# The third stage of a three-part transformer layer: rounds unrolled, work spread over the engines anew

**Profiler page.** One profiled execution on the slowest core, in us unless ns is written; L12 is line 12 of the kernel. 1 busy time (PEld: TensorE's weight loads), 2 busy tenths in 40 slices (PEclk: granted clock), 3 DMA queues, 4 the chain that ended last, 5 costly groups with the idle time before them and its releaser, 6 DMA issues.

```text
span 2742.7 us, 35299 instructions
## 1 busy us (share of the span) xinstructions
PE 2149.9 (78%) x11230; PEld 1426.8 (52%) x11230; DVE 1530.1 (56%) x2281; ACT 1263.8 (46%) x2296; POOL 693.5 (25%) x745
## 2 busy tenths in 40 slices
PE   4437777749999999999999999999999554436881
PEld 2225656526565565655656556565565333235881
DVE  3877676556565665656656466564655367740004
ACT  1236666526565565655656556565565300001220
POOL 1223343323122231222312223122231100003223
PEclk8769999869999999999999999999999876657996
DMA  1000000010010100101001010010100200006882
GB/s 52 0 1 0 0 0 0 0 50 25 25 50 25 47 27 25 50 25 47 28 25 50 25 48 26 25 50 25 49 26 25 80 0 0 0 13 241 299 292 85
DMA packets 75131, 127.51 MB, mean 46 GB/s; under 512 B 7521, under 2 KB 59361, under 8 KB 69217
## 3 DMA queue, kind: packets, MB, share of 16 engines
q1 hardware_dynamic: 66944, 71.65, 8.3%
q0 software_dynamic: 8160, 55.54, 5.7%
HBM read 116.95 MB, written 10.22 MB: 46 GB/s over the span
## 4 chain that ended last, share of the span: by engine, by line
PE 49%; issue 19%; DVE 16%; ACT 8%; DMA 3%; POOL 2%; SPq 1%; DVEq 1%; POOLq 0%; ACTq 0%
PE ps L1347 13%; PE ps L1320 11%; PE ps L1295 8%; PE ps L1398 4%; ACT prob_a L623 3%; PE ps L1510 3%; ACT q_dup L693 3%; DVE q_dup L944 3%; DMA ys<-sorted_y 2%; DVE k_st L954 2%; DVE nmax L921 2%; PE ps L1407 2%; DVE nmax_a L862 2%; PE ps L1258 2%; PE ps L1239 2%
## 5 line engine op out<-in xcount | busy, mean ns | idle before, releaser
L498 POOL TENSOR_SCALAR prob<-prob,rinv 128x1536 f32<-128x1536 f32 x256 | 396.2, 1548 | 1169.1 <-DVE rinv L926 1169.1
L1320 PE MATMUL ps<-k_st,q_dup 128*128 128x512 f32 x1536 | 465.8, 422 | 62.7 <-DVE k_st L954 51.6
L921 DVE TENSOR_REDUCE nmax<-ps 128x1 f32<-128x1536 f32 x256 | 448.0, 1750 | 74.4 <-PE ps L1320 58.3
L674 ACT ACTIVATE prob<-ps,nmax 128x1536 f32<-128x1536 f32 x256 | 394.8, 1542 | 204.7 <-DVE nmax L921 204.7
L1347 PEld LDWEIGHTS ps<-ident,prob 128*128 128x128 f32 x3072 | 362.3, 141 | 188.4 <-issue 100.5
L1347 PE MATMUL ps<-ident,prob 128*128 128x128 f32 x3072 | 445.4, 277 | 10.4 <-ACT probT L685 8.3
L685 ACT ACTIVATE probT<-ps 128x512 f32<-128x512 f32 x512 | 288.5, 595 | 316.3 <-PE ps L1347 316.3
L1398 PE MATMUL ps<-probT,v_b 128*64 128x512 f32 x1536 | 343.8, 597 | 0.3 <-DVE probT L936 0.3
L936 DVE COPY probT<-ps 128x512 f32<-128x512 f32 x256 | 177.0, 692 | 280.4 <-PE ps L1347 280.4
L1320 PEld LDWEIGHTS ps<-k_st,q_dup 128*128 128x128 f32 x1536 | 261.4, 190 | 136.3 <-DVE k_st L954 69.0
L944 DVE SCALAR_TENSOR_TENSOR q_dup<-ps,q_dup 64x512 fp32r<-64x512 f32 x128 | 88.1, 688 | 245.4 <-ACT q_dup L693 242.4
(11 more groups left out here) (195 smaller groups left out, 2906.6 us busy)
## 6 DMA issues: line engine op xcount, KB each, us to landing
memT<-in_ctxT SPq DMA_DIRECT2D x32, 1024.0 KB, 5.6
wq_s<-in_b_wq SPq DMA_DIRECT2D x32, 128.0 KB, 2.1
wk_s<-in_b_wk SPq DMA_DIRECT2D x32, 128.0 KB, 2.3
wm_s<-in_b_wm SPq DMA_DIRECT2D x32, 128.0 KB, 2.5
wv_s<-in_b_wv SPq DMA_DIRECT2D x32, 128.0 KB, 5.5
wo_s<-in_b_wo SPq DMA_DIRECT2D x32, 128.0 KB, 2.0
sorted_y<-zeros SPq DMA_DIRECT2D x1, 2944.0 KB, 11.1
ys<-sorted_y SPq DMA_DIRECT2D x23, 128.0 KB, 2.9
```

The lines of the kernel that those rows point to most:

```text
L498: g.tensor_scalar(prob[:, u % NPROB, :], prob[:, u % NPROB, :], rinv[:, u:u + 1], 1.0, ALU.mult, ALU.mult)\
L674: a.activation(prob[:, u % NPROB, :], ps[:, 3 * (u % 2):3 * (u % 2) + 3, :], ACT.Exp, bias=nmax[:, u:u + 1], accum_out=rsum[:, u:u + 1]).t ...
L921: v.tensor_reduce(nmax[:, u:u + 1], ps[:, 3 * (u % 2):3 * (u % 2) + 3, :] .rearrange("p a n -> p (a n)"), AX, ALU.max, negate=True).then_i ...
L1320: last = pe.matmul(ps[:, 3 * (u % 2) + c, :], q_dup[:, h, part, qt * P:(qt + 1) * P], k_st2[:, h, c * 512:(c + 1) * 512], start=part == 0, ...
```

**Old kernel.**

| what | us |
| --- | --- |
| median of 3 runs | 2748.79 |
| the profiled execution's own time | 2744.55 |
| its span in the trace | 2742.7 |
| TensorE busy (matmuls) | 2149.9 |
| VectorE busy | 1530.1 |
| ScalarE busy | 1263.8 |
| GpSimd busy | 693.5 |

**Task.**

```python
def _mha(x, Wqkv, bqkv, Wo, bo):
    S, B, _ = x.shape
    hd = D // H
    qkv = x @ Wqkv.T + bqkv
    ...
    scores = jnp.einsum('bhqd,bhkd->bhqk', q, k) * (1.0 / np.sqrt(hd))
    att = jax.nn.softmax(scores, axis=-1)
    o = jnp.einsum('bhqk,bhkd->bhqd', att, v)
    o = o.transpose(2, 0, 1, 3).reshape(S, B, D)
    return o @ Wo.T + bo
...
    logits = xf @ Wg.T
    idx = jnp.argmax(logits, axis=-1)
...
y = _layer_norm(x + _mha(x, Wqkv, bqkv, Wo, bo), g1, be1)
z = _layer_norm(y + _moe(y, Wg, W1, b1, W2, b2), g2, be2)
...
x = x + _L0_ffn_ref(_layernorm(x, axis=-1), ...)
```

**Modification.** The four rounds are unrolled, with an order of work written for each engine. The layer norms of all four rounds come first, with buffers of their own for each round. TensorE adds the bias of Q, K and V with a matmul of ones against a row of biases, split in two float32r parts, and ScalarE copies the projection out of PSUM. The product of weights and values is one instruction for each query row (four before), and the sum over the four keys is two additions of halves in place of one reduction. GpSimd computes the fourth query row: its score product, its weighted values and its two additions. The scores of the next round stand ahead of the norm of the round before. The norm's scale and shift are fused into its two passes, written straight to y, and the argmax is done once for all 16 tiles. The lines added, at their core (the functions they replace are printed above):

```diff
+        def weigh_c(eng, p, s):
+            return eng.tensor_tensor(prod[:, s, :, :].rearrange("p k (h d) -> p k h d", h=HC),
+                                     qkv[:, p, :, 2 * D:3 * D].rearrange("p k (h d) -> p k h d", h=HC),
+                                     sc[:, p, s, :, :].unsqueeze(3).broadcast_to([P, B, HC, DC]), ALU.mult)
+        def add_halves(eng, s):
+            return eng.tensor_tensor(prod[:, s, 0:2, :], prod[:, s, 0:2, :], prod[:, s, 2:4, :], ALU.add)
+        def add_rest(eng, p, s):
+            return eng.tensor_tensor(o_c[:, p % 2, s, :], prod[:, s, 0, :], prod[:, s, 1, :], ALU.add)
...
+                def score_prod_pool(p):
+                    s = B - 1
+                    g.wait_ge(c_qkv, 6 * p + B)
+                    if p > 0:
+                        g.wait_ge(c_o_pool, p)
+                    g.tensor_tensor(prod[:, s, :, :], qkv[:, p, :, D:2 * D],
+                                    qkv[:, p, s, 0:D].unsqueeze(1).broadcast_to([P, B, D]), ALU.mult).then_inc(c_prod_pool, 1)
+                def weigh_pool(p):
+                    s = B - 1
+                    g.wait_ge(c_qkv, 6 * p + 6)
+                    g.wait_ge(c_att, p + 1)
+                    weigh_c(g, p, s).then_inc(c_av_pool, 1)
+                    g.wait_ge(c_av_pool, p + 1)
+                    add_halves(g, s).then_inc(c_half_pool, 1)
+                    if p >= 2:
+                        g.wait_ge(c_otr, KT * (p - 1))
+                    g.wait_ge(c_half_pool, p + 1)
+                    add_rest(g, p, s).then_inc(c_o_pool, 1)
+                for n in range(TPB):
+                    power(n)
+                for p in range(TPB):
+                    score_prod_pool(p)
+                    if p > 0:
+                        power(TPB + p - 1)
+                    weigh_pool(p)
+                power(2 * TPB - 1)
...
+                def qkv_out(n):
+                    for t in range(B):
+                        a.wait_ge(c_qkv_ps, n * 6 + t + 1)
+                        a.activation(qkv[:, n, t, 0:2 * D], ps[:, t, :], ACT.Copy).then_inc(c_qkv, 1)
+                    for j in range(2):
+                        a.wait_ge(c_qkv_ps, n * 6 + B + j + 1)
+                        a.activation(qkv[:, n, 2 * j:2 * j + 2, 2 * D:3 * D],
+                                     ps[:, 4 + j, :].rearrange("p (t n) -> p t n", n=D), ACT.Copy).then_inc(c_qkv, 1)
+                def exp_c(p):
+                    a.wait_ge(c_exp_in, p + 1)
+                    a.activation(sc[:, p, :, :, :], sc[:, p, :, :, :], ACT.Exp, scale=DC ** -0.5).then_inc(c_exp, 1)
...
                 uT_out(0)
+                qkv_out(0)
                 uT_out(1)
+                qkv_out(1)
+                uT_out(2)
+                exp_c(0)
+                oT_c_out(0)
+                exp_c(1)
+                qkv_out(2)
+                uT_out(3)
+                yT_out(0)
+                oT_c_out(1)
+                exp_c(2)
+                qkv_out(3)
+                yT_out(1)
+                oT_c_out(2)
+                exp_c(3)
+                yT_out(2)
+                oT_c_out(3)
+                yT_out(3)
...
+                v.tensor_copy(bq_r[0:1, :], bqkv[0:1, :]).then_inc(c_setup, 1)
+                v.wait_ge(c_setup, 3)
+                v.tensor_tensor(bq_r[32:33, :], bqkv[32:33, :], cast(bq_r[0:1, :]), ALU.subtract).then_inc(c_setup, 1)
...
+                def score_prod(p, s):
+                    v.tensor_tensor(prod[:, s, :, :], qkv[:, p, :, D:2 * D],
+                                    qkv[:, p, s, 0:D].unsqueeze(1).broadcast_to([P, B, D]), ALU.mult).then_inc(c_prod, 1)
+                def score_sum(p, s):
+                    if s < B - 1:
+                        v.wait_ge(c_prod, p * (B - 1) + s + 1)
+                    else:
+                        v.wait_ge(c_prod_pool, p + 1)
+                    v.tensor_reduce(sc[:, p, s, :, :], prod[:, s, :, :].rearrange("p k (h d) -> p k h d", h=HC),
+                                    AX, ALU.add).then_inc(c_sc, 1)
+                def scores_c(p):
+                    v.wait_ge(c_qkv, 6 * p + B)
+                    if p > 0:
+                        v.wait_ge(c_o, (B - 1) * p)
+                    score_prod(p, 0)
+                    score_prod(p, 1)
+                    score_sum(p, 0)
+                    score_prod(p, 2)
+                    score_sum(p, 1)
+                    score_sum(p, 2)
+                    score_sum(p, 3)
...
+                def weigh_all(p):
+                    v.wait_ge(c_qkv, 6 * p + 6)
+                    v.wait_ge(c_att, p + 1)
+                    n = (B - 1) * p
+                    if p >= 2:
+                        v.wait_ge(c_otr, KT * (p - 1))
+                    weigh_c(v, p, 0).then_inc(c_av, 1)
+                    weigh_c(v, p, 1).then_inc(c_av, 1)
+                    v.wait_ge(c_av, n + 1)
+                    add_halves(v, 0).then_inc(c_half, 1)
+                    weigh_c(v, p, 2).then_inc(c_av, 1)
+                    v.wait_ge(c_half, n + 1)
+                    add_rest(v, p, 0).then_inc(c_o, 1)
+                    v.wait_ge(c_av, n + 2)
+                    add_halves(v, 1).then_inc(c_half, 1)
+                    v.wait_ge(c_av, n + 3)
+                    add_halves(v, 2).then_inc(c_half, 1)
...
+                def out_c(p):
+                    y = tiles(y_sb)[:, p, :, :]
+                    v.wait_ge(c_proj, p + 1)
+                    v.wait_ge(c_res, p + 1)
+                    v.tensor_tensor(y, y, ps[:, 6:8, :].rearrange("p a n -> p (a n)")
+                                    .rearrange("p (t n) -> p t n", n=D), ALU.add).then_inc(c_sumr, 1)
+                    v.wait_ge(c_sumr, p + 1)
+                    moments(TPB + p, lambda t: tiles(y_sb)[:, p, t, :])
                     for t in range(B):
+                        yt = tiles(y_sb)[:, p, t, :]
+                        last = v.scalar_tensor_tensor(yt, yt, mv_c[:, TPB + p, t, 0:1], g1[:, :], ALU.subtract, ALU.mult)
+                    last.then_inc(c_cen, 1)
+                    v.wait_ge(c_rstd, TPB + p + 1)
+                    v.wait_ge(c_cen, p + 1)
                     for t in range(B):
+                        yt = tiles(y_sb)[:, p, t, :]
+                        last = v.scalar_tensor_tensor(yt, yt, rstd_c[:, TPB + p, t:t + 1], be1[:, :], ALU.mult, ALU.add)
+                    last.then_inc(c_y, 1)
...
+                moments(0, x_tiles(0))
+                moments(1, x_tiles(1))
                 norm(0)
+                moments(2, x_tiles(2))
                 norm(1)
+                moments(3, x_tiles(3))
+                for n in range(TPB):
+                    if n >= 2:
+                        norm(n)
+                    residual(n)
+                for p in range(TPB):
+                    scores_c(p)
+                    if p > 0:
+                        out_c(p - 1)
+                    softmax_c(p)
+                    weigh_all(p)
+                out_c(TPB - 1)
+                v.wait_ge(c_lg_out, TPB)
...
+                v.tensor_reduce(lgm[:, :], lg[:, :, :], AX, ALU.max).then_inc(c_arg, 1)
...
+                        pe.matmul(ps[:, t, :], ones_r[:, :], bq_r[:, 0:2 * D], start=True, stop=False)
+                        for k in range(KT):
+                            last = pe.matmul(ps[:, t, :], uT[:, k, t * P:(t + 1) * P], wqkv_c[:, k, 0:2 * D],
+                                             start=False, stop=k == KT - 1)
+                        last.then_inc(c_qkv_ps, 1)
...
+                turn_u(0)
                 qkv_of(0)
+                turn_u(1)
                 qkv_of(1)
+                turn_u(2)
+                project_o(0)
+                qkv_of(2)
+                pe.wait_ge(c_sumr, 1)
+                turn_u(3)
+                logits(0)
+                project_o(1)
+                qkv_of(3)
+                logits(1)
+                project_o(2)
+                logits(2)
+                project_o(3)
+                logits(3)
```

More of the change, by code:

```diff
@@ L179, in build @@
         rank = sb("rank", [P, E], ctx=ctx_c)
-        uT = sb("uT", [P, KT, S], ctx=ctx_c)
[L181 to L188, removed]
+        bq_r = sb("bq_r", [64, 3 * D], F32R, ctx=ctx_c)
+        ones_r = sb("ones_r", [64, P], F32R, ctx=ctx_c)
+        stats_c = sb("stats_c", [P, 2, B, 6], ctx=ctx_c)
+        mv_c = sb("mv_c", [P, 2 * TPB, B, 2], ctx=ctx_c)
+        ve_c = sb("ve_c", [P, 2 * TPB, B], ctx=ctx_c)
+        rstd_c = sb("rstd_c", [P, 2 * TPB, B], ctx=ctx_c)
+        xn_c = sb("xn_c", [P, TPB, B, D], ctx=ctx_c)
+        uT = sb("uT", [P, KT, S], ctx=ctx_c)
+        qkv = sb("qkv", [P, TPB, B, 3 * D], ctx=ctx_c)
+        prod = sb("prod", [P, B, B, D], ctx=ctx_c)
+        sc = sb("sc", [P, TPB, B, B, HC], ctx=ctx_c)
+        scm = sb("scm", [P, TPB, B, HC], ctx=ctx_c)
+        scs = sb("scs", [P, TPB, B, HC], ctx=ctx_c)
+        o_c = sb("o_c", [P, 2, B, D], ctx=ctx_c)
         oT_c = sb("oT_c", [P, KT, S], ctx=ctx_c)
```

(130 more changed lines are left out.)

142 lines of the change are left out of this document (33 added, 109 removed).

**Forecast.** VectorE was taken to set the third stage's pace, alternating with TensorE; overlapped, 56 us of start, three rounds of 29.5 and a tail of 25 give 169 us, 86 less than 255: 2664 us, range 2648 to 2688.

**Outcome.** Faster: a run takes 3.4% less time than it did.

The changed kernel takes 2655.68 us (median of 4 runs, 2652.81 to 2659.51) against 2749.60 us (median of 4): a ratio of 0.9657, 95% interval 0.9639 to 0.9676, or 94 us less. The profiled execution has a span of 2651.5 us (2742.7 before).

A forecast was written before the change was run, and what follows sets the result against it.

The forecast's parts named there:

- The start, up to the first weighted sum: Third stage: 56 us until the first weighted row sum, as ScalarE queues the first exponential behind two QKV projections and a transposition.
- The three rounds: Third stage after the first weighted sum: three rounds of 29.5 us, VectorE and TensorE each needing about 30 and overlapping.
- The tail behind the last weighted sum: End of the third stage: 25 us, from output projection 8, norm 8, logits 6 and argmax 2.
- The stage as a whole: Third stage: 169 us, 86 less than 255, on the path that sets the end.
- VectorE's work in a round: Third stage: 28 us of VectorE per round, where a steady round before had VectorE busy for 42.
- The step that failed: GpSimd's row in the third stage: about 5 to 8 us behind the softmax, against VectorE's 7 to 8, hence hidden.
- the longer of the two prices taken for a product on GpSimd: GpSimd's row: each product of 1024 elements was priced at 2.4 to 4.5 us; the longer is 4.5.
- The additions of 512 and of 256 elements: VectorE's weighted sum for three rows: half adds of about 0.7 and 0.4 us, after products of about 1.2.
- The forecast's list of what VectorE loses in a round: QKV copy-out with bias, strided sums and products (replaced), one score product, y copy, one norm pass, three argmax chains.
- TensorE was forecast to keep its 28 us a round: Third stage: TensorE keeps 28 us per round and gains about 2.6 us of bias matmuls.
- The strongest way to slower: GpSimd's 4.5 us products hold VectorE up through shared memory access: some 70 us a round, 2775 us; slower given 0.04.
- The stage after this one: Stage following the third: nothing of it starts earlier, so the 86 us saved lie on the path setting the end.

**Why the prediction was right in its sum, and where a step missed.**

The kernel became 94 us faster; forecast were 85, at 2664 us in a range of 2648 to 2688, and measured 2655.7. The main cause is that the path through VectorE in the third stage became shorter on two sides at once: its work fell from 168.8 to 130.1 us, and its idle time from 86.6 to 35.9. Runs took this apart. With the rounds in turn again on all engines, and all operations of the changed kernel kept, it takes 2680.9 us, so the overlap of rounds is worth 26 to 27 us. In the kernel before, leaving out the counting instruction behind each of VectorE's waits, with its rounds unrolled, gives 17 us, and not one arithmetic operation less. There, the weighted sum by one product and two additions gives 13 us. The stage differs by 26.6, 18.6 and 14.5 us in these three runs, some 60 of its 89.6; they start from two kernels, so that adding them is an estimate. Of the other 30 us one part was run: with the QKV copies back on VectorE, their bias still added by TensorE, the stage is 7.3 us longer. The rest was not run and is only argued from rows: the bias added in that copy-out (the two together took VectorE 14.1 us in the stage before), one argmax in place of four, and a norm in two passes.

- The start, up to the first weighted sum, was forecast as 56 us, because ScalarE's queue puts the first exponential behind two QKV projections and a transposition. Measured: 58.4 us, of which VectorE waits 12.5 for that exponential. The mechanism is right. With the QKV copies taken off ScalarE the wait was still 11.1 us, because the third round's transposed rows, ready only behind the second QKV projection, stand ahead of it as well.
- The three rounds, each from one round's weighted sum to the next, were forecast as 29.5 us each, VectorE and TensorE both busy for nearly all of it. Measured: 28.5, 30.6 and 25.6; the third has no QKV projection beside it (TensorE busy for 13.3 us, VectorE for 25.1). The tail behind the last weighted sum was forecast as 25 us, with parts that add up to 24, and measured as 22.9. The stage as a whole: 169 forecast, 165.9 measured.
- VectorE's work in a round was forecast as 28 us, and that held in the sum (27.4, 27.4 and 25.1), but not in its parts. The step that failed is the one on GpSimd: that its row of the weighing (the products of weights and values, and their additions) takes 5 to 8 us beside VectorE's three rows, which take 7 to 8, and so costs nothing. GpSimd took 6.3 us, as forecast, but VectorE's three rows took 11.8. The trace of the kernel before already held a sign of it: the longer of the two prices taken for a product on GpSimd, 4.5 us, is that of an operation that waited for VectorE (its rows stand in the last section). An addition of 256 elements took 2.56 us beside GpSimd, and 0.42 with all rows on VectorE. With GpSimd relieved of its row, VectorE weighs four rows in 8.4 us, less than three rows beside GpSimd. The additions of 512 and of 256 elements had been estimated at about 0.7 and 0.4 us, which is what they take when GpSimd is silent.
- That the sum held all the same is luck: the 4 us by which the weighing was longer met an error of the other sign. The forecast's list of what VectorE loses in a round leaves out the norm of the input rows and the residual, which the change moves ahead of all rounds; they were 4.7 us of VectorE's work in a round before (2267.14 to 2273.67 in the trace), and no round of the changed kernel has them.
- That failed step cost the forecast little for another reason too: with all rows on VectorE the kernel takes 2651.2 us, no difference that can be told from the spread, and the stage 162.2 us against 165.9. Most of what VectorE saves in the rounds it waits for TensorE's output projection: 15.1 us in place of 11.1.
- TensorE was forecast to keep its 28 us a round and gain 2.6 for the bias. In the two rounds with a QKV projection it was busy for 26.2 and 27.9 us, some 3.5 for the bias included. The granted clock there is 0.85 and 0.83; in the rounds before it was 0.65. The busy time taken from the old rows was that of the lower clock.
- The strongest way to slower was contention between GpSimd and VectorE for memory, at some 70 us a round and 2775 us; with the forecast's own start and tail, three such rounds would give 2785. The contention is real and its size was wrong: three rows alone would take about 6.3 us (an estimate, three quarters of the 8.4 of four rows), so that it lengthened the weighing by some 5.5 us in a round.
- The stage after this one was counted as unchanged; from the end of the mask to the end of the span it took 294.5 us, 297.3 before. This and the 3 us in the stage are most of the 8 us between forecast and result; the remainder is within the spread of single runs (2652.8 to 2659.5).

**What to carry to other kernels.**

Read an engine's idle time in two parts, the few long waits and the many gaps of 0.15 us behind its own results: here the gaps were worth 17 us, and attaching the wait to the next operation, with two looped rounds unrolled, removed them. Before work moves to GpSimd, ask whether VectorE will run operations with two SBUF inputs in the same microseconds: a row that took GpSimd 6 us slowed VectorE by more than it took off (11.8 us for three rows beside it, 8.4 for four alone). When two engines each need nearly all of a round, taking work off one of them moves the time by less than the work (here 9 us of VectorE's work moved the stage by 3.7); and when an order of work is put back for a test, every engine's queue has to be looked at, or the test measures a wait of its own making.

**What the runs showed of the hardware.**

VectorE's operations with two inputs in SBUF did not share with GpSimd's, but waited for one to end: the addition of 512 elements that started at 2241.63 ended 0.56 us after GpSimd's operation, and the one of 256 that started at 2244.96 ended 0.29 us after it; with all rows on VectorE, beside a silent GpSimd, they take 0.69 and 0.42. The Trainium skill, page "SBUF — State Buffer", section "Who interferes with whom", states that a VectorE instruction with two SBUF inputs contends with a GpSimd instruction that reads SBUF, that the ports they share are an exclusive lock, and that the order of issue decides who blocks. The trace agrees, by the ends of these operations.

GpSimd waited for VectorE in the same way, already in the first stage of the kernel before (start, length; the rows of two views):

```profile
63.72 2.29 DVE L826 TENSOR_TENSOR sq<-qk,t_cos 128x2048 f32<-128x2048 f32 x1
66.05 3.31 DVE L301 TENSOR_TENSOR cen<-qk,t_sin 128x1024 f32<-128x1024 f32 x1
```

```profile
63.77 4.51 POOL L301 TENSOR_TENSOR cen<-qk,t_sin 128x1024 f32<-128x1024 f32 x1 [10.74 <-DVE qk L824]
```

GpSimd's operation started 0.05 us behind VectorE's first and ended 2.27 us after that one's end. Another operation of GpSimd on 1024 elements, with VectorE idle, took 2.35 us in all.

The clock granted to TensorE differed with what it had done before. Eight transpositions each, in order of time, of the changed kernel:

```profile
2234.78 1.04 PE L1551 MATMUL ps<-ident,xn_c 128*128 128x128 f32 x8
...
2279.91 1.94 PE L1585 MATMUL ps<-ident,o_c 128*128 128x128 f32 x8 [0.38 <-ACT lg L802]
...
2323.68 1.97 PE L1600 MATMUL ps<-ident,y_sb 128*128 128x128 f32 x8 [6.75 <-DVE y_sb L1170]
```

The first took 1.04 us straight behind a QKV projection, at a granted clock of 1.00 (the level of 2.4 GHz). The last took 1.97 us behind 6.75 us of waiting for VectorE, at 0.50 (1.2 GHz). The second took 1.94 us, also at 0.50, with only 0.38 us of idle time before it: the clock had fallen during the small matmuls of the logits just ahead (0.73 over 2277.00 to 2279.60). Over the stage the granted clock rose from 0.64 to 0.76, and a matmul of 512 columns of QKV took a mean of 653 ns in place of 760, so that the same work cost TensorE less.
